# Queries and weighed queries of all pairs in plain f32, with the start of an attention kernel reordered

### Which function is being tuned?

```python
x_n = layer_norm(context, ln1_w, ln1_b)
lat = layer_norm(layernorm(x), ln2_w, ln2_b) * (1 + cond) + cond
q = lat @ Wq.T
k, v = split(concatenate((x_n, lat)) @ Wkv.T)
w = softmax(q @ k.T / 8)             # per head, over 1601 + 256 keys
x = x + (w @ v) @ Wo.T
# then: x = x + top-2 of 16 experts + shared expert, on layernorm(x)
```

### What does the change do?

Queries and weighed queries of all pairs are made in plain f32, as those of the first pair were already: the low halves of the query weights, of the tokens, of the queries and of the keys go, and a pair's g is four products of 64 rows, the two heads on separate halves of the rows and into separate banks. ScalarE normalises 3 + 4 rows instead of 2 + 2, VectorE 1 instead of 2 and GpSimd 4 + 3 instead of 4 + 5. The second value products come after maxima 4 and 5 instead of 7 and 8, the folded value weights after 8 to 13, maxima 1 to 4 of the first pair get a product of constants ahead of them in the same bank, whose result is overwritten, and one fold moves from VectorE to ScalarE. Two of the four high halves of row groups (ScalarE) and three of the low halves (GpSimd) are made in the loop. The load of the late expert weights comes after the last queries.

```diff
-ACT_ROWS = [range(LATS, LATS + 2), range(KT - 2, KT)]
-DVE_ROWS = range(LATS + 2, LATS + 4)
-POOL_ROWS = [range(LATS + 4, LATS + FULL // 2), range(LATS + FULL // 2, KT - 2)]
+ACT_ROWS = [range(LATS, LATS + 3), range(KT - 4, KT)]
+DVE_ROWS = range(LATS + 3, LATS + 4)
+POOL_ROWS = [range(LATS + 4, LATS + FULL // 2), range(LATS + FULL // 2, KT - 4)]
 VALUE_PARTS = H // 4
 KEY_PAIRS = [(0, 1), (1, 4), (4, PAIRS)]
 LATE_LOWS = (NT - 13, NT - 9, NT - 3, NT - 1)
 BUSY = (9, 2, 4, 2)
-TURN_LATE_AT = 6
-OTHERS_WQ_LOW = 3
-VALUE_PRODUCTS_AFTER = {7: range(0, 2), 8: range(2, 4)}
-VALUE_HALVES_FROM = 9
+TURN_LATE_AT = 7
+VALUE_PRODUCTS_AFTER = {4: range(0, 2), 5: range(2, 4)}
+VALUE_HALVES = range(8, 14)
+PADDED = range(1, 5)
+ROWS_LOW = {1: 2, 2: 7, 3: 9}
+ROWS_HIGH = {2: 4, 3: 5}
...
-        at[4] += [("g", 1, 0), ("g", 1, 1)]
+        at[3] += [("g", 1, 0), ("g", 1, 1)]
...
-            k = 5 + 6 * j // 16 if p == 0 else [0, 0, 1, 1, 2, 2, 3, 4, 5, 5, 6, 6, 7, 7, 8, 8][j]
+            k = 4 + 6 * j // 16 if p == 0 else [0, 0, 1, 1, 2, 2, 3, 4, 5, 5, 6, 6, 7, 7, 8, 8][j]
...
+        q = sb("q", [P, SX])
+        context_keys = sb("context_keys", [P, PAIRS, P])
+        wk = (context_keys, wk_t.rearrange("p (t d) -> p t d", d=D))
...
-            if j == 1:
+            if j == 0:
                 return score[:, SBANKS - 1, :]
-            return (o_ps[:, 1, :], score[:, 1, :])[j % 2 if j < 2 * VALUE_PARTS else 0]
+            return (score[:, 1, :], o_ps[:, 1, :])[j % 2 if j < 2 * VALUE_PARTS else 1]
...
-            sp.wait_ge(value_copied, VALUE_PARTS)
-            sp.wait_ge(wq_split, 2)
-            sp.dma_start(late_raw[:, :, :], a["units"][:, READY:UNITS, :]).then_inc(late_in, 16)
...
+            i, n = TURNS.turn(("q", PAIRS - 1))
+            sp.wait_ge(value_copied, VALUE_PARTS)
+            sp.wait_ge(filled[i], n)
+            sp.dma_start(late_raw[:, :, :], a["units"][:, READY:UNITS, :]).then_inc(late_in, 16)
...
-            nc.gpsimd.tensor_tensor(lat_lo[:], lat_t[:], lat_hi[:].bitcast(F32), ALU.subtract).then_inc(lat_done, 1)
...
-            pool.wait_ge(others_wq_high, 1)
-            nc.gpsimd.tensor_tensor(wq_lo[:, P:2 * P], wq_raw[:, P:2 * P], wq_hi[:, P:2 * P].bitcast(F32), ALU.subtract).then_inc(wq_split, 1)
-            for g, (lo, hi) in enumerate(GROUPS):
+            def rows_low(g):
+                lo, hi = GROUPS[g]
                 pool.wait_ge(high_set, g + 1)
                 if hi == KT:
                     hi = KT - 1
@@ -483,7 +467,7 @@
                 nc.gpsimd.tensor_tensor(rows_lo[:, lo:hi, :], rows_in[:, lo:hi, :], rows_hi[:, lo:hi, :].bitcast(F32),
                                         ALU.subtract).then_inc(rows_split, 1)
 
-
+            rows_low(0)
...
-                if n == OTHERS_WQ_LOW:
-                    pool.wait_ge(others_wq_high, 2)
-                    nc.gpsimd.tensor_tensor(wq_lo[:, 2 * P:], wq_raw[:, 2 * P:], wq_hi[:, 2 * P:].bitcast(F32), ALU.subtract).then_inc(wq_split, 1)
+                for g in range(1, len(GROUPS)):
+                    if n == ROWS_LOW[g]:
+                        rows_low(g)
...
-            def keys_high(s, c):
+            def keys_out(s, c):
                 lo, hi = KEY_PAIRS[c]
                 first = 1 - s
-
-                def outs(m):
-                    m = m[:, 0:(hi - lo) * D].rearrange("p (t d) -> p t d", d=D)[:, :, first:D]
-                    return [(wk[s][h][HEAD[h], lo:hi, first:D], m[HEAD[h]]) for h in range(2)]
-                take(("wk", s, c), outs, wk_hi_done)
-
-            def first_keys_out(t):
-                first = 1 - t
-                take(("wk", t, 0), lambda m: [(first_keys[t][:, first:D], m[:, first:D])])
+                take(("wk", s, c), lambda m: [(wk[s][:, lo:hi, first:D], m[:, 0:(hi - lo) * D].rearrange("p (t d) -> p t d", d=D)[:, :, first:D])])
 
             def weighed_high(p):
-                for s in range(2):
-                    take(("g", p, s), lambda m: [(g_hi[p % 2][:, s, :], m)], g_hi_done)
-
-            def first_weighed_high():
                 for h in range(2):
-                    take(("g", 0, h), lambda m: [(g_hi[0][:, :, SX * h:SX * h + SX], m.rearrange("p (s n) -> p s n", s=2))], g_hi_done)
+                    take(("g", p, h), lambda m: [(g_hi[p % 2][:, :, SX * h:SX * h + SX], m.rearrange("p (s n) -> p s n", s=2))], g_hi_done)
...
+            def fold(t, w, bias, signal):
+
+                chain(nc.scalar.activation(t[:], ident[:], ACT.Copy, scale=w))
+                chain(nc.scalar.activation(t[0:1, 1:P], minus_one[:].to_broadcast([1, D - 1]), ACT.Copy, scale=w[0:1, :]))
+                nc.scalar.activation(t[:, 0:1], bias, ACT.Copy).then_inc(signal, 1)
...
-            first_keys_out(0)
+            act.wait_ge(consts_done, 1)
+            keys_out(0, 0)
             i, n = TURNS.turn(("lat",))
             act.wait_ge(affine_done, 1)
             act.wait_ge(filled[i], n)
-            for dst, signal in ((lat_t, lat_set), (lat_hi, emptied[i])):
-                nc.scalar.activation(dst[:], misc[:, i, 0:SX], ACT.Identity, scale=q_affine[:, 0:1], bias=q_affine[:, 1:2]).then_inc(signal, 1)
-            take(("q", 0), lambda m: [(first_q, m[:, 0:SX])])
-            first_keys_out(1)
-            first_weighed_high()
+            nc.scalar.activation(lat_t[:], misc[:, i, 0:SX], ACT.Identity, scale=q_affine[:, 0:1], bias=q_affine[:, 1:2]).then_inc(emptied[i], 1)
+            take(("q", 0), lambda m: [(q[:], m[:, 0:SX])])
+            keys_out(1, 0)
             act.wait_ge(rstd_done, 2)
             normalise(0)
+            weighed_high(0)
             for j in range(2):
                 cols_high_copy(j)
             for j in range(2):
                 value_weights_out(j)
+            for j in range(2):
+                cols_copy(j)
             act.wait_ge(rstd_done, 3)
             normalise(1)
-            for j in range(2):
-                cols_copy(j)
+            value_weights_out(2)
             for j in range(2, COL_CHUNKS):
                 cols_high_copy(j)
-            for j in range(2, VALUE_PARTS):
-                value_weights_out(j)
+            value_weights_out(3)
             for j in range(2, COL_CHUNKS):
                 cols_copy(j)
-            act.wait_ge(wq_in, 16)
-            nc.scalar.activation(wq_hi[:, P:2 * P], wq_raw[:, P:2 * P], ACT.Copy).then_inc(others_wq_high, 1)
-            for g in range(len(GROUPS)):
-                rows_high(g)
-                value_weights_out(VALUE_PARTS + g)
+            value_weights_out(4)
+            rows_high(0)
+            value_weights_out(5)
+            fold(t2, lat_w[:], lat_b[:], t2_done)
+            value_weights_out(6)
+            rows_high(1)
             for n in range(LEAD):
                 exps(n)
+            value_weights_out(7)
...
+                    for g in (2, 3):
+                        if (p, k) == (0, ROWS_HIGH[g]):
+                            rows_high(g)
...
-            def queries_high(p):
+            def queries_out(p):
                 i, n = TURNS.turn(("q", p))
                 dve.wait_ge(filled[i], n)
-                for h in range(2):
-                    for rows in HEAD:
-                        ins = nc.vector.tensor_copy(q_hi[rows, SX * h:SX * h + SX], misc[HEAD[h], i, 0:SX])
-                ins.then_inc(q_hi_done, 1)
-
-            def queries_low(p):
-                low(("q", p), q_hi_done, p, lambda m: [
-                    (q_lo[rows, SX * h:SX * h + SX], m[HEAD[h], 0:SX], q_hi[HEAD[h], SX * h:SX * h + SX]) for h in range(2) for rows in HEAD])
-
-            def keys_low(s, c):
-                pairs = slice(*KEY_PAIRS[c])
-                first = 1 - s
-
-                def outs(m):
-                    m = m[:, 0:(pairs.stop - pairs.start) * D].rearrange("p (t d) -> p t d", d=D)[:, :, first:D]
-                    part = [wk[s][h][:, pairs, first:D] for h in range(2)]
-                    return [(part[h][HEAD[1 - h]], m[HEAD[h]], part[h][HEAD[h]]) for h in range(2)]
-                low(("wk", s, c), wk_hi_done, 2 * (c - 1) + s + 1, outs)
+                nc.vector.tensor_copy(q[:], misc[:, i, 0:SX]).then_inc(emptied[i], 1)
 
             def weighed_low(p):
-                for s in range(2):
-                    low(("g", p, s), g_hi_done, 2 * p + s + 1, lambda m: [(g_lo[p % 2][:, s, :], m, g_hi[p % 2][:, s, :])])
-
-            def first_weighed_low():
                 for h in range(2):
                     c = slice(SX * h, SX * h + SX)
-                    low(("g", 0, h), g_hi_done, h + 1,
-                        lambda m: [(g_lo[0][:, :, c], m.rearrange("p (s n) -> p s n", s=2), g_hi[0][:, :, c])])
+                    low(("g", p, h), g_hi_done, 2 * p + h + 1,
+                        lambda m: [(g_lo[p % 2][:, :, c], m.rearrange("p (s n) -> p s n", s=2), g_hi[p % 2][:, :, c])])
...
-            fold(t2, lat_w[:], lat_b[:], t2_done)
...
-                            queries_high(u[1])
-                            if u[1] <= 2:
```

(106 more changed lines are left out.)

### Where does the old version spend its time?

The page is one execution under the profiler, slowest core; times in us unless marked ns, Lnnn a source line. Parts: engine busy times, 40 slices in busy tenths (PEclk is TensorE's granted clock), DMA queues, the critical chain, the costliest instruction groups (busy, mean ns, idle before and its releaser), DMA issues. The chain is left out here.

```text
span 298.1 us, 4449 instructions; the slowest of 8 cores (295.4 to 298.1 us)
## 1 busy us (share of the span) xinstructions
PE 279.9 (94%) x1460; PEld 228.9 (77%) x1460; DVE 194.0 (65%) x428; ACT 189.1 (63%) x377; POOL 209.7 (70%) x225
## 2 busy tenths in 40 slices
PE   7879889989999998999999999999999999888995
PEld 5547666758888886788888888888888788667994
DVE  5765966785668657875686677667666413557662
ACT  2638755558567855785677668656866797634552
POOL 5986858537788655978776877777888979513564
PEclk9977999999999999999999999999999999999999
DMA  7700008000000000300000000000000000000000
GB/s 174 238 3 0 1 16 328 1 0 0 2 0 0 2 1 1 132 2 1 0 2 0 0 2 1 0 3 0 0 2 0 0 1 3 0 0 0 3 2 18
DMA packets 2405, 7.02 MB, mean 24 GB/s; under 512 B 397, under 2 KB 974, under 8 KB 2254
## 3 DMA queue, kind: packets, MB, share of 16 engines
q1 hardware_dynamic: 2238, 6.60, 7.0%
q10 hardware_dynamic: 144, 0.13, 0.2%
HBM read 6.60 MB, written 0.13 MB: 23 GB/s over the span
## 5 line engine op out<-in xcount | busy, mean ns | idle before, releaser
L500 POOL TENSOR_TENSOR p_lo<-p,p_hi 128x512 fp32r<-128x512 f32 (+1 forms) x116 | 150.0, 1298 | 53.9 <-ACT p_hi L582 44.8
L581 ACT ACTIVATE p<-score 128x512 f32<-128x512 f32 (+1 forms) x120 | 72.3, 603 | 70.3 <-PE score L1036 67.2
L813 DVE TENSOR_REDUCE part_max<-misc 128x1 f32<-128x418 f32 (+1 forms) x128 | 76.7, 638 | 33.8 <-PE misc L1131 23.1
L582 ACT ACTIVATE p_hi<-score 128x512 fp32r<-128x512 f32 (+1 forms) x120 | 71.7, 598 | 0.0
L1034 PE MATMUL o_ps<-p_hi,keys_split 128*128 128x512 f32 (+1 forms) x120 | 48.7, 406 | 1.9 <-POOL p_lo L500 1.1
L1034 PE MATMUL score<-g_hi,keys_split 128*128 128x512 f32 (+1 forms) x120 | 47.8, 399 | 1.1 <-DVE g_hi L824 1.0
L1036 PE MATMUL o_ps<-p_lo,keys_split 128*128 128x512 f32 (+1 forms) x120 | 47.4, 395 | 0.0
L1036 PE MATMUL score<-g_lo,keys_split 128*128 128x512 f32 (+1 forms) x120 | 47.3, 394 | 0.0
L1035 PE MATMUL o_ps<-p_hi,keys_split 128*128 128x512 f32 (+1 forms) x120 | 47.3, 394 | 0.0
L1035 PE MATMUL score<-g_hi,keys_split 128*128 128x512 f32 (+1 forms) x120 | 47.1, 393 | 0.0
L1131 PE MATMUL misc<-keys_split,g_hi 128*128 128x418 f32 (+1 forms) x96 | 34.2, 419 | 1.2 <-DVE projections L773 1.0
(11 more groups left out here) (225 smaller groups left out, 479.2 us busy)
## 6 DMA issues: line engine op xcount, KB each, us to landing
early<-in_units SPq DMA_DIRECT2D x2, 960.0 KB, 7.6
early<-in_units SPq DMA_DIRECT2D x1, 1536.0 KB, 6.5
early<-in_ctx SPq DMA_DIRECT2D x2, 384.0 KB, 3.4
early<-in_wv SPq DMA_DIRECT2D x2, 256.0 KB, 6.3
early<-in_wo_t SPq DMA_DIRECT2D x2, 256.0 KB, 7.4
early<-in_wk_t SPq DMA_DIRECT2D x1, 448.0 KB, 9.3
early<-in_wq_t SPq DMA_DIRECT2D x1, 448.0 KB, 9.6
head<-in_head ACTq DMA_DIRECT2D x1, 130.5 KB, 3.0
```

The costliest lines, as they stand in the source:

```text
L500: nc.gpsimd.tensor_tensor(p_lo[0:k, n % RP, :], p32[0:k, n % R32, :], p_hi[0:k, n % RP, :].bitcast(F32), ALU.subtract).then_inc(lows_done, 1)
L581: nc.scalar.activation(p32[0:k, n % R32, :], score[0:k, n % SBANKS, :], ACT.Exp)
L582: nc.scalar.activation(p_hi[0:k, n % RP, :], score[0:k, n % SBANKS, :], ACT.Exp).then_inc(exps_done, 1)
L813: nc.vector.tensor_reduce(part_max[:, part, c:c + 1], misc[:, i, 0:width], AX.X, ALU.max).then_inc(emptied[i], 1)
```

### What were the times without the change?

| what | value |
|---|---|
| median of 3 runs | 301.8 us (301.12 to 302.58) |
| the profiled execution's own time | 299.88 us |
| its span on the slowest core (core 5) | 298.1 us |
| TensorE busy | 279.9 us (94%) |
| GpSimd busy | 209.7 us (70%) |
| VectorE busy | 194.0 us (65%) |
| ScalarE busy | 189.1 us (63%) |
| TensorE's granted clock from 20 to 30 us | 0.71 |

### What was expected?

TensorE, busy 94% of the span, was taken to bound the kernel. 301.8 - 1.5 (loop waits) - 0.5 (late rows) - 1.3 (clock) - 1.2 (splits and fold) = 297.3 us, range 294.0 to 301.5 us.

### What happened to the run time?

The kernel now needs 3.1% less time.

The changed kernel takes 292.55 us (median of 4 runs, 291.87 to 293.03), before 301.69 us (4 runs, 301.12 to 302.58): ratio 0.9693, 95% interval 0.9659 to 0.9727.

The account below looks back on a forecast made before the run.

Parts of the forecast that it names:

- TensorE stays within 0.1 us a pair: Loop: f32 weighed queries 0.87 us side by side, from 0.92; queries about 0.43 us, from 0.35; TensorE's time nearly unchanged.
- The waits behind VectorE's low halves are worth 1.5 us: Loop: the 0.97 us wait behind VectorE's casts and low halves and smaller ones of the first pairs go, 1.5 us.
- Holding the clock is worth 1.3 us: Start: core 5, at clock 0.989, is 2.1 us longer than core 0 at full clock; 1.3 us of it gained.
- What holds the clock: Start: earlier value products and filler products fill TensorE's idle time, which should hold the clock, 1.3 us.
- Late rows on ScalarE: 0.5 us: Start: GpSimd normalises three late rows instead of five, 1.6 us less; ScalarE's rows come behind its copies, so 0.5 us.
- splits and fold out of the start: 1.2 us: Before the first score: two row groups' splits and a fold leave, 1.2 us, partly given back in GpSimd's loop work.
- The way to the other side: Heads' products do not overlap (6 us), row splits stall first tiles (1 us): 304 us; slower by over 0.5% had 0.08.

Follow-up runs that it names:

- the new start alone: Kernel before with the new row shares, early value products, fillers, fold on ScalarE and row groups split in the loop, split products kept: 295.55 us against 301.18 us.

### Why was the prediction wrong?

The direction was right, the size was not: 4.4 us of gain were forecast, to 297.3 us, and 9.1 us were measured, to 292.55 us. The steps that failed are terms of the sum: the waits in the loop were put at 1.5 us and measured 5.8 us, the clock was put at 1.3 us and is worth about 3 us, and the cost of the f32 forms in TensorE's time, put at nothing, is 2.1 us.

The main cause of the measured gain is that TensorE no longer waits for VectorE's and GpSimd's low halves in the loop, no longer waits in the start for rows that are normalised late, and no longer drops to half clock there. Its work did not shrink: at full clock it was busy for 277.2 us on a core of the kernel before and for 279.6 us on the slowest core after. With the plain f32 forms alone the kernel took 298.32 instead of 301.18 us, 2.9 us less. With the new start alone it took 295.55 us, 5.6 us less, of which some 2.8 us are a shorter start and first pair at equal clock and about 3 us are the clock. Together that is 8.5 us, nearly the whole.

- **"TensorE stays within 0.1 us a pair."** Wrong. Each undisturbed pair takes 0.42 us longer (27.92 instead of 27.50 us). The queries rose by 0.1 us as forecast (three fp32r passes to one f32 product, 0.43 us). The weighed queries were to fall from 0.92 to 0.87 us, the two heads running side by side. They do run side by side, but take 1.27 us from the product before them to the one behind, beyond what those two cost themselves: the loads of the 64-row weights start at 146.48 us together with their own product, not under the product before it, and so does the load of the first 128-row weights behind them (147.54 us). Before, the load for the weighed queries' first product (154.28 us) ran 0.23 us ahead of the product (154.51 us). Each change between the two forms leaves about 0.1 us open, and each half of the work takes 0.53 instead of 0.43 us. Over pairs two and four to seven that is 2.1 us lost.
- **"The waits behind VectorE's low halves are worth 1.5 us."** This term was mis-sized most: the first pair fell by 4.5 us (34.07 to 29.56 us) and the third by 1.3 us (31.22 to 29.90 us), 5.8 us in all (5.0 us with the f32 forms alone). The forecast priced one wait of 0.97 us in the third pair and took the first pair's for small. But in the first pair TensorE waited 3.63 us from the first score to the second shift. VectorE had a chain of 9.1 us without a gap behind the shift (33.36 to 42.46 us: fold, casts and low halves of queries, keys and weights), TensorE's weighed queries stood behind its end (42.57 us), GpSimd waited 3.02 us for one of the casts, and the low halves of the exponentials stood behind its work on the weights. At the pair's end 3.5 us of VectorE's casts and low halves of the next queries (58.77 to 62.26 us) stood ahead of the last two maxima, and TensorE's shift waited 1.02 us. With the f32 forms alone and the fold still on VectorE the first pair took 30.41 us; with the fold moved and the low halves kept, 33.30 us. So the f32 forms are worth 3.7 us of the 4.5 and the fold and the rest of the new order 0.8 us. In TensorE's own timeline these are six waits of at most 1.02 us, named after VectorE, GpSimd, ScalarE and "issue", which hides how many of them stand behind VectorE's queue.
- **"Holding the clock is worth 1.3 us."** The mechanism was right, the term too small. The profile of before showed the slowest core at 0.989, 2.1 us behind one at full clock, and the forecast took part of it. The metric is the slowest core of every execution, and in most timed executions of the kernel before the slowest core stood at 0.98 to 0.986, at 297.4 to 300.1 us, against 295.6 us for those at full clock. With the new start no core stood under 0.997. The new start alone gave 5.6 us, and 2.8 us between cores at full clock, which leaves about 3 us for the clock on the slowest core. In one execution of the kernel with the f32 forms alone a core that ran from 20 to 25 us at 0.50 took 4.4 us longer from the first maximum to the first shift than another at 1.00 (16.90 against 12.46 us).
- **What holds the clock.** The forecast named earlier value products and fillers together, and it is either. Without the fillers 292.59 us and no loss of clock; with the value products late but the fillers there, 294.06 us and none; with both gone the slowest cores fell to 0.98 to 0.991 and the kernel took 295.97 us. Before, core 5 was granted 0.90 from 15 to 20 us and 0.50, the lower level of 1.2 GHz, from 20 to 25 us, after a stretch in which TensorE was busy 3.19 of 5 us; in the changed kernel TensorE is busy 5.00 of 5 us there and stays at 1.00, 2.4 GHz. The Trainium skill, "TensorE: Matmul & The Clock Gate", Part 1, says that the clock gate follows how busy the array has been; the order of these rows agrees with it. They do not tell which core drops: in the kernel with the f32 forms alone a core that was busy for only 2.79 us from 15 to 20 us stayed at 1.00, and three others, busy for 3.4 us, fell to 0.50 behind it. Why one core drops and another does not stays open.
- **"Late rows on ScalarE: 0.5 us; splits and fold out of the start: 1.2 us."** Both terms rest on the wrong wait. With the old shares of rows the changed kernel took 292.33 us: worth nothing once the value products are early. The first score follows the first shift by 1.38 us (26.41 to 27.79 us), as it did before (1.37 us), so between these two nothing was gained; what the splits and the fold gave ahead of the shift was not measured by itself. A gain of this size was there, but for the most part from the place of the value products: they fill the time in which TensorE waited for the late rows, and the stage from the first maximum to the first shift takes 11.5 us at full clock; with the products late it takes 12.8 us and the kernel 1.5 us more. So the sum of the two terms (1.7 us; the first shift comes about 2 us earlier at equal clock) was near by luck, for a reason that was not the forecast's.
- **The way to the other side** (heads not side by side, stalls in the first tiles by the row splits) did not come: no wait of the first pair behind its first score is left over 0.1 us in the changed kernel, with the row splits in it. Only in the kernel with the new start alone, where VectorE's and GpSimd's low halves stayed, did a row split on ScalarE ahead of the weighed queries lengthen a wait, from 0.49 to 0.97 us.
- **The sum of the misses.** The loop's waits gave 4.3 us more than forecast, the clock about 1.6 us more, the start 0.3 us more, and the longer pairs took 2.1 us back: about 4.1 of the 4.7 us by which the forecast missed. Part of the error in the waits was hidden by the error in the cost of the f32 forms.

For the start at equal clock, what the earlier rows and copies add beside the value products is not separated: the new start alone is 2.8 us better at equal clock, of which 0.8 us lie in the first pair and about 1.3 to 1.5 us are the products' place; 0.5 to 0.7 us stay open.

### What carries over to other kernels?

Where one engine has a chain of small works in a stage, follow that engine's timeline from end to end and ask when the first result that TensorE needs comes out of it; the single waits on TensorE's side, each of about 1 us or less and under several names, added up to 3.6 us in one pair here. Where the metric is the slowest of many cores, size a clock loss by the lowest core of several executions, not by the one that was profiled, and put work that has to be done anyway into the idle time before the drop: here it held the clock as well as fillers did, and gave 1.5 us more (292.59 us with early work and no fillers, 294.06 us with fillers and late work). A swap of the product's form that should cost TensorE the same on paper can still cost time where products of 64 rows and of 128 rows meet, 0.35 us at each pair's weighed queries here.

### What did the runs show of the hardware?

- Weight loads of 64-row products were not made under a running 128-row product, nor the other way: the load starts with its own product (146.48 and 147.54 us), and about 0.1 us stays open at each change, where loads of 128 rows behind 128 rows start 0.23 us ahead. It is the 64 rows and not f32 that goes with this: in the changed kernel the load of an f32 product on all 128 rows (139.85 us) also starts 0.23 us ahead of its product (140.08 us). The Trainium skill, "TensorE: Matmul & The Clock Gate", Part 3, says in its list of what overlaps that a weight load overlaps running products only when the row group differs, and a little before that loads to the background weight buffer are pulled ahead too. Here loads for all 128 rows ran ahead under products on the same 128 rows (154.28 us against 154.51 us), so the measurement decides against the first sentence as it stands; it agrees with the second.
- Two f32 products on separate halves of the rows run side by side: four of 256 columns take 1.06 us (146.48 to 147.54 us), where one after the other at the 0.43 us of the queries' product would be 1.7 us, an estimate.
- The drop to half clock differs from core to core under the same program: in one execution of the kernel with the f32 forms alone cores 2, 3 and 6 showed a mean clock of 1.000 and core 0 0.980.
